# Keys and queries of a cross attention fetched during the projection, all values made behind it

## What was changed

In the two layers, no value tile is made in the first block any more. In the third layer the 32 tiles are made between the 32 pairs of the first scores, one to a pair, and in the last layer six behind each group of four score matmuls, until the 32 are done. ScalarE no longer writes the fp32 copy: VectorE computes (bank + bias) - first part from the PSUM bank, and TensorE's reuse of a bank waits for VectorE instead of ScalarE. SyncE fetches the queries once the two query items have landed, behind the third item's stores, and the key stacks of heads 0 to 3 once the first ten items have landed, behind the eleventh item's stores, on the queue of the stores. The second block fetches the remaining stacks.

```diff
+class Stacks:
+    def load(self, eng):
+        h = self.loaded
+        stack_keys(eng, self.keys[:, h % self.ring, :], self.kd, h, self.landed[h % self.ring])
+        self.loaded += 1
+    def ready(self, eng, h):
+        eng.wait_ge(*self.landed[h % self.ring].reached(16 * STACK_DMAS * (h // self.ring + 1), since=self.since[h % self.ring]))
+    def load_queries(self, eng, qs, qd):
+        stack_queries(eng, qs, qd, self.queries_in)
+        self.queries_loaded = True
...
+AHEAD = 4
 def split_columns(...):
-        full = sb("full", [P, RING, BANK])
...
                     if i >= 4:
-                        pe.wait_ge(*whole.reached(i - 3))
+                        pe.wait_ge(*taken.reached(i - 3))
...
-                    nc.scalar.activation(full[:, r, 0:width], src, ACT.Identity, bias=bias)
                     nc.scalar.activation(part[:, 0, r, 0:width], src, ACT.Identity, bias=bias).then_inc(*whole.step())
...
-                    chain(nc.vector.tensor_tensor(l, full[:, r, 0:width], part[:, 0, r, 0:width], ALU.subtract))
+                    nc.vector.scalar_tensor_tensor(out=l, in0=core.bank[i % 4][:, 0:width], scalar=bias, in1=part[:, 0, r, 0:width],
+                                                   op0=ALU.add, op1=ALU.subtract).then_inc(*taken.step())
+                    dve.wait_ge(*taken.reached(i + 1))
...
                         sp.dma_start(store(k, j), part[:, k, i % RING, 0:width]).then_inc(*stored[i % RING].step(16))
+                    done = i - 1
+                    if done == jobs[0][2] - 1:
+                        all_stored(sp, done)
+                        stacks.load_queries(sp, qs, core.query_parts)
+                    if done == jobs[0][2] + jobs[1][2] // DT - 1:
+                        all_stored(sp, done)
+                        for h in range(AHEAD):
+                            stacks.load(sp)
...
 def exponentials(...):
-    waiting, rest = values.early + WAITING, LATE - WAITING
+    waiting = values.early + (0 if stacks.loaded else WAITING)
+    rest = ST - waiting
...
 def cross(...):
-        values = Values(core, vp, w["v"], WAITING if attention is largest else LATE)
+        values = Values(core, vp, w["v"], late)
...
-    cross(core, w, biased_heads, 1.0 / float(HD) ** 0.5, largest)
+    cross(core, w, biased_heads, 1.0 / float(HD) ** 0.5, largest, ST)
...
 def largest(...):
+    values_beside = lambda at: range(min(ST, values.early + 6 * at), min(ST, values.early + 6 * (at + 1)))
...
-                    for v in range(values.early, ST):
-                        values.make(pe, v, banks=(0, 1))
-                    pe.wait_ge(*queries_in.reached(16 * SLOTS))
+                    stacks.queries_ready(pe)
...
                             score(n, c + 3)
+                        for v in values_beside(at):
+                            values.make(pe, v, banks=(0, 1))
```

More of the change, by code:

```diff
@@ L1392, with __init__, queries_ready @@
 STACK_DMAS = 3
+class Stacks:
+    def __init__(self, core, sb, ring):
+        self.kd, self.ring, self.loaded = core.key_parts, ring, 0
+        self.keys = sb("ks", [STACK + ROWS_M, ring, S], BF16)
+        self.landed = [core.counter(f"stack_in{i}") for i in range(ring)]
+        self.since = [c.count for c in self.landed]
+        self.queries_in, self.queries_loaded = core.counter("queries_in"), False
+        self.queries_since = self.queries_in.count
+    def load(self, eng):
[7 more added lines that the diff above has]
+        self.queries_loaded = True
+    def queries_ready(self, eng):
+        eng.wait_ge(*self.queries_in.reached(16 * SLOTS, since=self.queries_since))
 def start_context(core, sp, src):
@@ L1402, in start_context, with split_columns @@
     core.context_in = landed.sem, landed.count
-def split_columns(core, jobs, values):
+AHEAD = 4
+def split_columns(core, jobs, values, stacks, qs):
     nc = core.nc
@@ L1412, in split_columns @@
     RING = 5
-    made, whole, rest = (core.counter(x) for x in ("made", "whole", "rest"))
+    made, whole, rest, taken = (core.counter(x) for x in ("made", "whole", "rest", "taken"))
     stored = [core.counter(f"part_stored{i}") for i in range(RING)]
     with core.scratch() as sb:
-        full = sb("full", [P, RING, BANK])
         left = sb("left", [P, 2, BANK])
@@ L1451, in _ @@
                 chain = Chain(dve, core.counter("dve_chain"))
-                for i, (_, _, _, width, _) in enumerate(items):
+                for i, (_, _, _, width, bias) in enumerate(items):
                     r = i % RING
@@ L1461, in _, with all_stored @@
             def _(sp):
+                def all_stored(eng, last):
+                    for r in range(RING):
+                        if last >= r:
+                            eng.wait_ge(*stored[r].reached(16 * PARTS * ((last - r) // RING + 1)))
                 for i, (_, store, j, width, _) in enumerate(items):
@@ L1529, in stack_queries, with exponentials @@
         eng.dma_start(qs[i * HD:(i + 1) * HD, :, :], qd[Q_PART[i]]).then_inc(*landed.step(16))
-def exponentials(core, oT, qs, qd, kd, values, scale):
+def exponentials(core, oT, qs, stacks, values, scale):
     nc = core.nc
@@ L1545, in exponentials @@
     STEPS = NG * ST
-    RING = 10
     PAIRS = GROUP * TT * CUT // 2
@@ L1549, in exponentials @@
     per_head = TT * CUT
-    waiting, rest = values.early + WAITING, LATE - WAITING
+    waiting = values.early + (0 if stacks.loaded else WAITING)
+    rest = ST - waiting
     values_beside = lambda j: range(waiting + rest * j // PAIRS, waiting + rest * (j + 1) // PAIRS)
-    stack_in = [core.counter(f"stack_in{i}") for i in range(RING)]
     shifted, weighed, mixed, scored, top, best, turned, placed, out_, ones_in, paired, copied, topped = (core.counter(x) for x in (
         "shifted", "weighed", "mixed", "scored", "top", "best", "turned", "placed", "put", "ones_in", "paired", "copied", "topped"))
-    queries_in = core.counter("queries_in")
     with core.scratch() as sb:
-        ks = sb("ks", [STACK + ROWS_M, RING, S], BF16)
+        ks = stacks.keys
         pT = sb("pT", [P, 2, GROUP * T])
@@ L1567, in _ @@
             def _(sp):
-                stack_keys(sp, ks[:, 0, :], kd, 0, stack_in[0])
-                for h in range(1, NH):
+                for h in range(stacks.loaded, NH):
                     if h >= RING:
                         sp.wait_ge(*shifted.reached(((h - RING) // GROUP + 1) * ST))
-                    stack_keys(sp, ks[:, h % RING, :], kd, h, stack_in[h % RING])
+                    stacks.load(sp)
             @block.gpsimd
@@ L1583, in score_pair @@
                     if 2 * j % per_head == 0:
-                        pe.wait_ge(*stack_in[h].reached(16 * STACK_DMAS))
+                        stacks.ready(pe, h)
                     if j >= 3:
@@ L1597, in score @@
                     if a % per_head == 0:
-                        pe.wait_ge(*stack_in[head % RING].reached(16 * STACK_DMAS * (head // RING + 1)))
+                        stacks.ready(pe, head)
                     if i >= 3:
@@ L1642, in mix @@
                     last.then_inc(*mixed.step())
-                for v in range(values.early, values.early + WAITING):
+                for v in range(values.early, waiting):
                     values.make(pe, v, banks=(3, 7))
-                pe.wait_ge(*queries_in.reached(16 * SLOTS))
+                stacks.queries_ready(pe)
                 for j in range(PAIRS):
@@ L1667, in _ @@
             def _(act):
-                stack_queries(act, qs, qd, queries_in)
-                for v in range(values.early, values.early + WAITING):
+                if not stacks.queries_loaded:
+                    stacks.load_queries(act, qs, core.query_parts)
+                for v in range(values.early, waiting):
                     values.keep(act, v, banks=(3, 7))
@@ L1776, in cross_wants, with cross @@
     return wants
-def cross(core, w, heads, scale, attention):
+RING, KEYS = 10, 4
+def cross(core, w, heads, scale, attention, late):
     kd, qd = core.key_parts, core.query_parts
@@ L1799, in cross, with biased_heads @@
         vp = sb("vp", [P, ST, VROW])
-        values = Values(core, vp, w["v"], WAITING if attention is largest else LATE)
-        heads(core, store_k, store_q, w, values)
+        values = Values(core, vp, w["v"], late)
+        qs = sb("qs", [STACK + ROWS_M, NH, T], BF16)
+        ring = KEYS if attention is largest else RING
         with core.scratch() as sb2:
-            qs = sb2("qs", [STACK + ROWS_M, NH, T], BF16)
-            attention(core, oT, qs, qd, kd, values, scale)
+            if heads is biased_heads:
+                stacks = Stacks(core, sb2, ring)
+                heads(core, store_k, store_q, w, values, stacks, qs)
+            else:
+                heads(core, store_k, store_q, w, values)
+                stacks = Stacks(core, sb2, ring)
+            attention(core, oT, qs, stacks, values, scale)
         finish(core, oT, w["o"], w.get("bo"), w.get("bv"))
```

(42 more changed lines are left out.)

## The computation

```python
def _L2_xattn_ref(queries, keys, values, Wq, bq, Wk, bk, Wv, bv, Wo, bo):
    q = (queries @ Wq + bq).reshape(B, L, N_HEADS, HEAD_DIM).transpose(0, 2, 1, 3)
    k = (keys @ Wk + bk).reshape(B, S, N_HEADS, HEAD_DIM).transpose(0, 2, 1, 3)
    v = (values @ Wv + bv).reshape(B, S, N_HEADS, HEAD_DIM).transpose(0, 2, 1, 3)
    weights = jax.nn.softmax(jnp.einsum('bhld,bhsd->bhls', q, k) * SCALE, axis=-1)
    out = jnp.einsum('bhls,bhsd->bhld', weights, v).transpose(0, 2, 1, 3).reshape(B, L, D_MODEL)
    return out @ Wo + bo

def _L3_xattn_ref(x, knowledge_embeddings, ...):       # q, k, v as above, with x @ W.T
    scores = jnp.einsum('bhsd,bhnd->bhsn', Q, K) / SCALE
    topk_scores, topk_indices = jax.lax.top_k(scores, 32)
    sparse_weights = jax.nn.softmax(topk_scores, axis=-1)
    context = jnp.einsum('bhsk,bhskd->bhsd', sparse_weights, sel_V)   # sel_V: V at those indices
    return context @ Wo.T + bo
```

## Where the time went without the edit

| | third layer's cross attention | last layer's |
|---|---|---|
| first part written by ScalarE (L1441) | 1158.5 us | 1629.9 us |
| second block begins | 1209.1 | 1687.8 |
| first score matmul | 1226.9 | 1705.3 |
| first maxima all found (last reduction starts, L1703) | 1268.05 | - |
| first search among the candidates of a query tile (L2436), first, second and third tile | - | 1712.67, 1722.19, 1731.72 |

### One profiled run, no edit

How to read it: one execution, slowest core, us unless ns; L and a number is a source line. 1 busy time by engine, 2 the same in 40 slices (tenths; PEclk the granted TensorE clock), 3 DMA queues, 4 the chain that set the end, 5 groups by cost and what they waited for, 6 DMA issues and landing times. The chain is left out here.

```text
span 2364.9 us, 31899 instructions
## 1 busy us (share of the span) xinstructions
PE 1796.8 (76%) x11528; PEld 1051.6 (44%) x11528; DVE 1353.4 (57%) x3366; ACT 1042.7 (44%) x1595; POOL 388.7 (16%) x245
## 2 busy tenths in 40 slices
PE   4558998947479995399968999458778888865499
PEld 3433443536234444288633443225434444433388
DVE  4948881649388823322348881233698888846500
ACT  1435666515356661011335666112246666642232
POOL 2670000003610000000050000000234444420000
PEclk9879998769699995599989998678879999986799
DMA  4172310011643101423272310522601112000332
GB/s 120 58 150 53 55 28 19 1 34 34 150 77 55 28 1 46 158 94 141 63 160 56 55 28 1 218 80 69 139 14 35 34 28 41 15 2 2 107 102 81
DMA packets 97454, 155.52 MB, mean 66 GB/s; under 512 B 19573, under 2 KB 80840, under 8 KB 90763
## 3 DMA queue, kind: packets, MB, share of 16 engines
q1 hardware_dynamic: 96523, 150.28, 24.6%
q10 hardware_dynamic: 768, 3.15, 0.9%
HBM read 126.39 MB, written 27.00 MB: 65 GB/s over the span
## 5 line engine op out<-in xcount | busy, mean ns | idle before, releaser
L1507 PE MATMUL psum<-area,ctxT 128*128 128x256 f32 x512 | 148.3, 429 | 41.1 <-PEq L97 40.1
L2252 PE MATMUL psum<-I-16503qs,I-16508ks 99*128 99x256 bf16 x872 | 142.7, 290 | 46.8 <-ACT I-16503qs L2350 25.2
L2346 ACT ACTIVATE I-16521pT<-psum 128x1024 f32<-128x1024 f32 x128 | 127.5, 1023 | 110.0 <-PE psum L2277 104.1
L1682 ACT ACTIVATE I-11860pT<-psum 128x1024 f32<-128x1024 f32 x128 | 131.1, 1024 | 63.7 <-PE psum L1626 62.0
L1682 ACT ACTIVATE I-6308pT<-psum 128x1024 f32<-128x1024 f32 x128 | 131.1, 1024 | 63.0 <-PE psum L1626 61.3
L1682 ACT ACTIVATE I-1118pT<-psum 128x1024 f32<-128x1024 f32 x128 | 131.1, 1024 | 62.8 <-PE psum L1626 61.1
L1507 PEld LDWEIGHTS psum<-area,ctxT 128*128 128x128 f32 x512 | 110.6, 219 | 78.6 <-issue 57.5
L2423 DVE MAX8 I-16509cand<-psum 128x8 f32<-128x128 f32 x512 | 119.0, 285 | 32.7 <-PE psum L2238 31.7
L1710 DVE TENSOR_REDUCE I-11861pm<-psum 128x1 f32<-128x512 f32 x192 | 122.3, 686 | 24.7 <-PE psum L1603 24.7
L1710 DVE TENSOR_REDUCE I-6309pm<-psum 128x1 f32<-128x512 f32 x192 | 122.3, 686 | 23.7 <-PE psum L1603 23.7
L1710 DVE TENSOR_REDUCE I-1119pm<-psum 128x1 f32<-128x512 f32 x192 | 122.3, 686 | 23.4 <-PE psum L1603 23.4
(11 more groups left out here) (661 smaller groups left out, 3710.6 us busy)
## 6 DMA issues: line engine op xcount, KB each, us to landing
I-15059up_w<-in_L_ffn_w SPq DMA_DIRECT2D x8, 1024.0 KB, 11.6
I-15060down_w<-in_L_ffn_w SPq DMA_DIRECT2D x8, 1024.0 KB, 11.3
I-29189up_w<-in_L_ffn_w SPq DMA_DIRECT2D x8, 1024.0 KB, 5.0
I-29190down_w<-in_L_ffn_w SPq DMA_DIRECT2D x8, 1024.0 KB, 7.6
I-10323up_w<-in_L_ffn_w1T SPq DMA_DIRECT2D x8, 896.0 KB, 4.6
I-10324gated_w<-in_L_ffn_w3T SPq DMA_DIRECT2D x8, 896.0 KB, 7.0
I-10325down_w<-in_L_ffn_w2T SPq DMA_DIRECT2D x8, 896.0 KB, 9.5
key_parts<-I-256part SPq DMA_DIRECT2D x48, 128.0 KB
```

The source lines that it names most:

```text
L1507: last = nc.tensor.matmul(bank[:, 0:D], self.core.ctxT[:, k, i * P:(i + 1) * P], self.w[:, k, :], start=k == 0, stop=k == DT - 1)
L1682: nc.scalar.activation(pT[:, i % 2, :].rearrange("p (a b) -> p a b", b=BANK), core.psum[:, 2 * (i % 2):2 * (i % 2) + 2, :], ACT.Exp, scale ...
L2252: last = nc.tensor.matmul(pair(j)[:, k // 2, (k % 2) * T:(k % 2 + 1) * T], ks[:, h % KEYS, (4 * i + k) * P:(4 * i + k + 1) * P], qs[:, h, ...
L2346: nc.scalar.activation(halves(pT[:, j % HELD, :]), pair(j), ACT.Exp, scale=scale).then_inc(*weighed.step())
```

## Timing with the edit

The kernel now needs 0.51% more time.

The change makes the kernel slower: 2377.22 us against 2365.47 us (medians of seven runs each), a ratio of 1.0051 with a 95% interval of 1.0034 to 1.0068. The profiled execution took 2381.23 us, its span is 2379.5 us at a mean granted clock of 0.859.

The account below looks back on a forecast made before the run. It took TensorE in the projection, then the fetch of queries and stacks, then VectorE's maxima as bounds. Third layer near zero and last layer +8 us gave +6 us, allowing for some overlap: 2371 us, range 2351 to 2384.

Parts of the forecast that it names:

- 3.1 MB of key stacks in the middle of the projection's stores: Projection: stacks behind the eleventh item's stores take near 18 us on their queue; item 17 stalls until item 12 has landed.
- the wait of 18 us before the first score: Third layer, second block: this wait goes, so the first score comes some 14 us earlier.
- VectorE's hold of 13.4 us: Last layer: VectorE's first small instruction, beside GpSimd's fill of the ones rows, holds it 13.4 us.
- maxima 7 us earlier: Last layer: despite early first scores, VectorE's maxima start only about 7 us earlier.
- the length of the first block: Projection: VectorE's steps, near 1.9 us an item, bound it; second block 4 us earlier (last layer), 3 us later (third).
- value tiles between the third layer's first scores: Third layer: 32 tiles beside 32 pairs make a pair cost TensorE 1.6 to 1.7 us, not 1.2; 14 us more.
- a tie: Third layer as a whole: 14 us won at the first score, 14 us lost beside the pairs, net near zero.
- Bursts of six value tiles in the last layer: Last layer's scores: six tiles, 5.2 us, behind each four scores exceed the ring of three banks; about 15 us lost.
- the net loss: Last layer: about 15 us lost to bursts against maxima about 7 us earlier, a net of +8 us.
- The strongest way to the other side: Projections: queue interleaves stores with stacks, both end near VectorE's pace, 15 us earlier; about 2350 us; no chance of its own.

## Looking back

### Why the prediction was right in its direction, right in part in its mechanism, and wrong in two terms

It forecast 2371 us and a slowdown of 6 us; the kernel took 2377.22 us against 2365.47 us, 11.75 us more.

**The main cause: 3.1 MB of key stacks in the middle of the projection's stores.** With the fetch of the four stacks taken out of the projection, and everything else of the change kept, the kernel took 2354.02 us instead of 2377.22: 23.2 us, more than the whole slowdown, and it turns the change into a gain (ratio to the kernel before 0.9953, interval 0.9941 to 0.9965). While the stacks move, the stores behind them on the same queue wait; the five buffers that hold the split keys on their way to DRAM run out; ScalarE waits 18.2 us in the last layer and 19.2 us in the third, and the block of the scores begins that much later. The prediction had this step.

**What the stacks bring for it is small, and this was only half seen.** It said that the wait of 18 us before the first score would go in the third layer, and it went (0.2 us). But that wait was for queries and stacks together. With the queries fetched early and the stacks late, the first score came 6.6 us behind the block's start, because just one stack of 0.8 MB has to land for it; the others land behind the scores. So the four stacks bought 6.4 us there, for a hold of 19.2 us. In the last layer they bought nothing: VectorE is held for 13.4 us anyway.

**VectorE's hold of 13.4 us: right.** The prediction said that one small instruction, beside GpSimd's fill of the ones rows, would keep the maxima back. Written by ScalarE instead, it took 0.31 us, the maxima began 0.8 us behind the block's start, and the kernel took 2367.58 us, 9.6 us less. The Trainium skill, page "SBUF — State Buffer", section "Who interferes with whom", describes a port pair that VectorE and GpSimd share as an exclusive lock, held for a whole instruction, and lists `tensor_scalar` among those that can need it. The traces agree: 13.40 us for a 128x128 instruction beside a fill of 13.75 us, and maxima read from PSUM that ran freely beside the same fill. The prediction's figure of maxima 7 us earlier did not come: they began at 1705.96 us, against 1705.93 before, because the block itself began 4.3 us later and not 4 us earlier.

**The step that failed: the length of the first block**, the projection, in which queries and keys are made, split and stored, 18 items in all. The prediction put the start of the last layer's second block, that of the scores, 4 us earlier and the third's 3 us later than before. They began 4.3 and 16.3 us later. The hold itself was sized well, near 18 us. What was mis-sized is the rest of the block. Without a hold of 18 us the forecast leaves some 36 us in either layer, about VectorE's three steps at 1.9 us an item; with the stacks fetched late the first blocks took 48.2 and 47.5 us. Three things are in the difference. The stores land at 192 GB/s, one item in 2.05 us, with the DMA engines only 0.55 busy. The fetch of the queries also held ScalarE once for 5.5 us. And the stores queue up: from ScalarE's last item to the second block 10.7 us passed in the last layer, 5.7 us of them SyncE's wait for landings behind the last store that it issued. An engine share of 0.43 before the change did not mean that the stores were cheap.

**The second mis-sized term: value tiles between the third layer's first scores.** It priced a pair of scores and a tile at 1.6 to 1.7 us of TensorE, 14 us more over 32 pairs; that is what two score records of 0.38 us and 0.86 us for a tile add up to. The trace has a pair and its tile every 1.30 us (scans at 1266.89, 1268.19 and 1269.49 us), and the scans end 45.2 us behind the block's first score, against 41.1 us before: some 4 us more. A score's record of 0.38 us overlaps its neighbour's: of the 1.30 us the tile takes 0.86, so 0.43 us are left for two scores. This error went the other way and hid most of the first in the third layer. Behind the scans 4.9 us more were won that nobody forecast, some 3 us of them within the first six exponentials, where TensorE's granted clock was 1.00 instead of 0.67 (1268 to 1275 us); in the 13 us before, TensorE had been busy without a gap beside the tiles, against 7.7 us before the change. So the third layer came out 2.7 us faster where a tie was forecast by errors that cancel, and that is luck.

**Bursts of six value tiles in the last layer: right.** It said that six tiles, 5.2 us, behind four scores exceed a ring of three banks and lose 15 us. The fourth search came 14.8 us later; about 2.6 us of this are the first burst, which ran at half clock (7.92 us, the next 5.34). But the prediction counted the bursts as the cause of the net loss, and there it gave the wrong weight: with the stacks late and the tiles back in the projection the kernel took 2352.51 us, against 2354.02 us with the tiles moved, which the intervals do not tell apart. The projection gives back what the bursts cost as long as nothing else fills it: its first block was 56.9 us with the tiles and 47.5 us without. With the stacks fetched in it, it was 67.8 us with the tiles and 64.5 us without: the hold leaves TensorE idle for 18 us in that very block, and the tiles fit into it. Putting only the tiles back won 5 us (2372.10 us), which by its interval is not told apart from nothing.

**The strongest way to the other side** was that the stacks and the stores share the queue without one holding the other. With the stacks on a queue of their own the kernel still took 2374.43 us, and each first block was about 4 us shorter. What held the stores there is open: the DMA engines were 1.02 busy in one of the two holds and about 0.74 in the other, and ScalarE's own waits put off the last two stacks.

**What won the 12 us once the stacks were late** was not isolated by a run, but it is narrowed: with the tiles back in the projection too the gain stayed (2352.51 us), so it comes from the early fetch of the queries and the missing fp32 copy, which no run tells apart. The traces show where it lies: the third layer, 455.7 us against 471.4, and there mostly in the wait for the first score, 6.6 us against 17.9, and in a first block of 48.2 us against 50.6. They overstate it, since the profiled execution with the stacks late was 4.4 us below its median.

### What to carry to other kernels

A prefetch is worth the wait that it removes and not the bytes that it moves: fetch ahead what the first consumer needs, and let the rest come behind it. Before putting a load among stores that go through a small ring, compare its duration (bytes over the measured rate) with what the ring can hold back, here five items of 2 us against 18 us. And take a store stream's rate from a stretch in which stores wait in the queue, not from the DMA engines' share: here they moved no more than 192 GB/s with that share at 0.55.

### What the hardware showed that was not expected

A store of 128 KB held SyncE for 0.57 us, three of them for 1.80 us, yet the three landed in 2.05 us: one queue gave 192 GB/s of stores with the DMA engines at 0.55, also where the issue was well ahead. The loads of the stacks ran at 177 GB/s with the engines at 0.92. Stores and loads from two queues moved 271 GB/s together for 6 us.

In the last layer TensorE did nothing from 1661 to 1692 us. Its granted clock was 0.58 on the mean from 1661 to 1679 us and 0.50 from 1680 to 1690 (half speed, 1.2 of 2.4 GHz). It stayed at 0.50 while TensorE waited another 12.3 us for VectorE behind its first three scores, and the first burst of six value tiles then took 7.92 us where the next took 5.34 us. The stacks are not the reason: with them fetched late the clock was 0.50 there as well, and the first burst took 7.74 us.
